# A decoder block on one Trainium2 core: the causal attention's query formed already turned, for two row tiles at a time

## The chip, the core and the metric

The kernel runs on one core of a Trainium2 chip. The metric is the device time of one execution in microseconds (us), given as the median of several runs. A difference of about 0.3% is what a measurement of this kernel can tell from no change.

## What is computed

The input x has 4 batches of 2048 rows of 512 numbers in float32. Three parts follow each other, each with a residual sum and a layer norm: causal self-attention with one head, cross-attention over 154 context rows with 16 heads, and a gated mixture of eight small experts. The change touches only the first part:

```python
scores = jnp.einsum('bqe,bke->bqk', x @ W_qk, x) * SCALE
scores = scores + (kpos - qpos) * alibi_slope[0]
scores = jnp.where(causal, scores, -jnp.inf)
attn = jax.nn.softmax(scores, axis=-1)
v = x @ W_v.T
...
x = _layernorm(x + _L0_attn_ref(x, L0_attn_W_qk, L0_attn_W_v, L0_attn_alibi_slope), axis=-1)
```

## The kernel before, in words

**Two parts.** `attention_part` computes the causal part for all four batches and stores its result x1 in DRAM twice, once in rows and once turned (columns on partitions). `post_part` then does the rest. Neither runs while the other does: between them all engines meet. The change lies wholly in `attention_part`.

**Split products.** Every float32 operand of a product is kept as a high part and a low part. ScalarE (ACT) copies the value rounded into the high tile, and VectorE (DVE) subtracts that from the value into the low tile. `product` (L53 to L58) then issues three matmuls: high by low, low by high, high by high. Each of them loads its own 128x128 stationary block first.

**Row tiles.** A batch has 16 row tiles of 128 rows (`NT`). For row tile i the kernel forms the query `q`, turns it, forms up to four chunks of causal scores against the turned x (`xT`, resident in SBUF), adds the slope bias and takes maxima on DVE, exponentiates on ACT, turns the weights (`pT`), multiplies them with v (`pv`), and finishes the row on DVE with the residual, the layer norm and the transposed copy of x1.

**Order of the work.** `loop_steps` (from L157 on) writes out one list of steps per batch by hand, and every engine walks through the same list and does its share of each step in that order. So an engine that waits in one step holds up its later steps. In row step i the list has scores(i), then the finishing `x1(i-2)`, then `weighted(i-1)`: the weights of the row before are turned and multiplied with v, and other work is put in at four places (`between[0]` after the first turn, `between[1]` after the first chunk of `pv`, `between[2]` after the last chunk but one, `between[3]` at the end). `exps(i)`, the splits of two further tiles of x, and one product go into `between[0]`. With `ahead` a step belongs to the next batch. The list runs once per batch: the first three batches share one hardware loop body (`Fori`, three turns), and a short piece before it ("first") and the last batch ("last") stand apart.

**The query before.** In row step i the query of tile i+1 is formed in `between[0]`: 12 matmuls with x's block stationary and 512 columns of the weight `wqk` moving, into a PSUM bank of the ring `mmp`. ACT copies it, scaled, to `q_row` (L568), which frees the bank. In `between[1]` TensorE (PE) turns it with four 128x128 transposes into a bank of the ring `trp` (L489). ACT takes the high part (L571) and DVE the low part (L644). The scores of tile i+1 wait for that. The ring `mmp` has two banks which query products, v products and `pv` take in turn: a product waits until the product two places before it has been taken out of its bank.

**The v products before.** Row steps 0 to 6 form v of tiles 2i+1 and 2i+2, the first in `between[1]` and the second at the end of the step. There the bank asked for is the one that `pv` has just filled, so PE waits for DVE's `out` (L671), which reads it.

**Finishing a row.** `out` (L671) adds the residual and takes moments. GpSimd (POOL) computes the reciprocal deviation (L421, L423), DVE normalises (`x1`, L681), turns 32x32 blocks into the low tile of `x1T_out` (`xt`, L687), ACT rounds that into the high tile (`xh`, L585), and DVE leaves the rest in the low tile (`xl`, L692). Two pairs of tiles alternate. POOL's queue stores them: it loads the residual rows (L417), waits for the moments, computes the deviation, waits for `x1`, stores the rows (L426), and then stores the turned halves of the row before (L431).

Of the kernel before, what the change touches and what calls it, by code (L numbers as in the profile page):

```python
# [33 lines left out]
Q = 32  # L34
# [94 lines left out]
def attention_part(nc, xT, ident, ready, turned, ctx, fold, x_rows, xT_tiles, wqk_d, wvT_d, slope_d, x1_d):  # L129
# [34 lines left out]
    def loop_steps(more):  # L164


        def turn(i):
            return [step("xt", i)] * (i >= 0)

        def high(i):  # L170
            return [step("xh", i)] * (i >= 0)

        def low(i):
            return [step("xl", i)] * (i >= 0)

        steps = []
        for i in range(NT):
            steps += [step("scores", i, k) for k in range(NCH[i])]
            steps += [step("x1", i - 2)] * (i > 1)
            splits = [step("xT", j) for j in (2 * i + LEAD, 2 * i + LEAD + 1) if j < NT]  # L180
            vs = [[step("v", 2 * i + 1)], [step("v", 2 * i + 2)]] if i < PAIRS else [[], []]
            if i == 0:
                steps += [step("exps", 0), *splits, step("q", 1), *vs[0], step("qT", 1), *vs[1]]
            elif i < NT - 1:
                turned = [*vs[0], step("qT", i + 1)]
                steps += weighted(i - 1, ([step("exps", i), *splits, step("q", i + 1), *turn(i - 2)],
                                          [*turned, *high(i - 2)], [], [*vs[1], *low(i - 2)]))
            else:
                ahead = [[step("xT", j, ahead=True)] if more else [] for j in range(LEAD)]
                steps += weighted(i - 1, ([step("exps", i), step("v", i), *ahead[0], *turn(i - 2)],  # L190
                                          [*ahead[1], *high(i - 2)], [*ahead[2], *low(i - 2)], []))
# [10 lines left out]
    PLANS = {"first": [step("xT", j) for j in range(LEAD)] + [step("q", 0), step("v", 0), step("qT", 0)],  # L202
             "loop": loop_steps(True), "last": loop_steps(False)}

    uses = {"tr": {kind: [s for s in plan if s[0] in ("qT", "pT")] for kind, plan in PLANS.items()},
            "mm": {kind: [s for s in plan if s[0] in ("q", "v") or (s[0] == "pv" and s[-1] == 0)]
# [15 lines left out]
    with ExitStack() as scope:  # L222
# [30 lines left out]
        pT = [split(f"pT{i}", [P, 512]) for i in range(2)]  # L253
        qT = split("qT", [P, C, P])
        q_row = sb("q_row", [P, D])
# [46 lines left out]
        v_full = sem("a_v_full")  # L302
        q_full = sem("a_q_full")
        v_hi = sem("a_v_hi")
        mm_free = [sem(f"a_mm_free{i}") for i in range(2)]
# [67 lines left out]
        def _(pool):  # L373
# [31 lines left out]
            pool.dma_start(ctx["vr_d"].rearrange("b p n -> p b n"), ctx_vr[:].rearrange("p b c n -> p b (c n)")) \  # L405
                .then_inc(c_stored, 16)
            for k, free in enumerate((*stored, *x1T_stored)):
                pool.dma_start(unused[:, k:k + 1], slope_d.broadcast_to([P, 1])).then_inc(free, 16)
            with pool.Fori(0, B) as b:
                for i in range(NT + 1):  # L410
# [17 lines left out]
                    for j in [i - 2] * (i > 1) + [i - 1] * (i == NT):  # L428
                        pool.wait_ge(x1T_ready, b * NT + j + 1)
                        for part in range(2):  # L430
                            pool.dma_start(x1T_d[part][bass.ds(b * (NT // 4) + j // 4, 1), :, j % 4].rearrange("g j p n -> p (g j) n"),  # L431
                                           x1T_out[j % 2][part][:].bitcast(F32).rearrange("p j c n -> p j (c n)")) \
                                .then_inc(x1T_stored[j % 2], 16)
            pool.wait_ge(c_stored, 96)

        @block.tensor
        def _(pe):
# [35 lines left out]
            def body(kind, batch, n):  # L473
                for key in PLANS[kind]:
# [3 lines left out]
                    if what == "q":  # L478
                        pe.wait_ge(xT_lo, b * NT + (FROM_ONE + i + 1))
                        out = taken(pe, "mm", kind, n, key)  # L480
                        for c in range(C):
                            last = product(pe, out[:], [t[:, c, i * P:(i + 1) * P] for t in xT],
                                           [t[:, c, :] for t in wqk], c == 0, c == C - 1)
                        last.then_inc(q_full, 1)
                    elif what == "qT":
                        out_of_bank(pe, "mm", kind, n, ("q", ahead, i))
                        out = taken(pe, "tr", kind, n, key)
                        for c in range(C):
                            last = pe.transpose(out[:, c * P:(c + 1) * P], q_row[:, c * P:(c + 1) * P], ident[:])  # L489
                        last.then_inc(tr_full, 1)  # L490
                    elif what == "scores":
                        if k == 0 and i > 0:
                            out_of_bank(pe, "tr", kind, n, ("qT", False, i))

# [3 lines left out]
                        for c in range(C):  # L498
                            last = product(pe, scores[k][:, 0:w], [t[:, c, :] for t in qT],
                                           [t[:, c, start:start + w] for t in xT], c == 0, c == C - 1)  # L500
# [27 lines left out]
                if kind != "last":  # L528
                    out_of_bank(pe, "tr", kind, n, ("qT", kind == "loop", 0))
                    out_of_bank(pe, "mm", kind, n, ("v", kind == "loop", 0))  # L530
# [4 lines left out]
        def _(act):  # L535
# [13 lines left out]
            def body(kind, batch, n):  # L549
                for key in PLANS[kind]:  # L550
# [13 lines left out]
                    elif what == "q":  # L564

                        act.wait_ge(q_full, b * NT + i + 1)
                        k = bank_of("mm", kind, key)
                        act.activation(q_row[:], mmp[k][:], ACT.Copy, scale=float(D) ** -0.5).then_inc(mm_free[k], 1)  # L568
                    elif what == "qT":
                        act.wait_ge(tr_full, position("tr", kind, n, key) + 1)  # L570
                        act.activation(qT[0][:], trp[bank_of("tr", kind, key)][:].rearrange("p (c n) -> p c n", c=C),  # L571
                                       ACT.Copy).then_inc(tr_hi, 1)
                    elif what == "pT":
# [23 lines left out]
        def _(dve):  # L597
# [25 lines left out]
            def body(kind, batch, n):  # L623
# [3 lines left out]
                for key in PLANS[kind]:  # L627
# [8 lines left out]
                    elif what == "v":  # L636
# [3 lines left out]
                           .then_inc(mm_free[k], 1)  # L640
                    elif what == "qT":
                        k = bank_of("tr", kind, key)
                        dve.wait_ge(tr_hi, position("tr", kind, n, key) + 1)
                        dve.tensor_tensor(qT[1][:], trp[k][:].rearrange("p (c n) -> p c n", c=C),  # L644
                                          qT[0][:].bitcast(F32), ALU.subtract).then_inc(tr_free[k], 1)
                    elif what == "pT":
# [934 lines left out]
```

## Time and profile before

| | us |
|---|---|
| runs | 2664.48, 2669.77, 2672.23 |
| median | 2669.77 |
| profiled execution | 2667.76 |
| its span, first to last instruction | 2666.3 |
| causal part within the span, first query product to last `pv` | about 71 to 1303 |

Times in the profile are microseconds from the start of the span. PE is TensorE's matmul stream and PEld its weight loads. A matmul's shown duration includes its way through the array, which overlaps the next matmul, so the pace of a stream is read from start to start, and not from the durations. An idle time in brackets is that of the engine just before the instruction, with what ended it; "issue" means that no wait which the profile shows ended it. PEclk is the granted TensorE clock: 1.00 is 2.4 GHz and 0.50 is 1.2 GHz.

### The profile page before, as it was taken

Reading aid. Unit: us, or ns where it says so; the run is one execution under the profiler, and the core shown is the slowest. Engines: PE = TensorE matmul, PEld = TensorE weight load, DVE = VectorE, ACT = ScalarE, POOL = GpSimd, SP = SyncE. Lnnn points to the kernel's source line nnn. Section 1 sums busy time; section 2 is a strip of 40 time slices with the busy share of each in tenths; the row PEclk is TensorE's granted clock in tenths of the full one; section 3 lists DMA queues with packets and bytes.
Section 4 is the critical chain, followed back from the end, with each engine's and each line's share of the span. In section 5 each row is a group of like instructions: output and inputs, shape, how many; then the busy total and the mean of one; then the engine's idle time right before and its main releaser. Section 6 shows DMA issues by size and latency. Waiting matters only on the chain.

```text
span 2666.3 us, 46678 instructions
## 1 busy us (share of the span) xinstructions
PE 2526.7 (95%) x14248; PEld 1996.6 (75%) x14248; DVE 1362.1 (51%) x4751; ACT 1227.8 (46%) x3555; POOL 805.0 (30%) x1288
## 2 busy tenths in 40 slices
PE   8899999999999999999768999999999999999997
PEld 4778878888788888788546777777777777777776
DVE  1444345434454445443345666656666655666655
ACT  1322223222232223222277666667666666666652
POOL 2112111111122112111213444444344444444444
PEclk9999999999999999999879999999999999999998
DMA  4321122111222113211612323122323122232101
GB/s 145 107 83 57 47 80 96 59 61 46 86 91 64 48 56 107 68 48 48 173 38 62 74 64 73 43 64 69 73 64 73 38 69 69 64 73 64 48 25 40
DMA packets 129304, 183.81 MB, mean 69 GB/s; under 512 B 11490, under 2 KB 80227, under 8 KB 129124
## 3 DMA queue, kind: packets, MB, share of 16 engines
q1 hardware_dynamic: 102308, 93.80, 14.2%
q0 software_dynamic: 26816, 87.94, 10.1%
q8 instruction: 72, 1.18, 0.2%
q14 instruction: 108, 0.88, 0.1%
HBM read 110.56 MB, written 71.14 MB: 68 GB/s over the span
## 4 chain that ended last, share of the span: by engine, by line
PE 31%; ACT 8%; DVE 7%; issue 4%; POOL 1%; DVEq 0%; ACTq 0%; DMA 0%; POOLq 0%
PE p_mmp L56 6%; PE p_mmp L58 6%; PE p_mmp L57 6%; ACT post_probs L1272 5%; DVE post_probs L1355 3%; PE p_trp L1163 3%; PE p_mmp L1187 2%; PE p_mmp L1185 2%; PE p_scores L1150 2%; PE p_trp L1120 2%; ACT post_qT L1288 1%; PE p_trp L1167 1%; ACT post_hT_hi L1239 1%; PE p_trp L1174 1%; ACT post_pT L1258 1%
## 5 line engine op out<-in xcount | busy, mean ns | idle before, releaser
L1272 ACT ACTIVATE post_probs<-post_probs,post_shift 128x154 f32<-128x154 f32 x1024 | 418.3, 411 | 128.9 <-DVE post_shift L1358 123.1
L580 ACT ACTIVATE attn_pT_hi<-a_trp 128x512 fp32r<-128x512 f32 (+3 forms) x160 | 84.9, 531 | 529.7 <-PE a_trp L507 529.7
L1355 DVE CUSTOM_DVE_ANT_0 post_probs<-p_scores,post_mask_row 128x154 f32<-128x154 f32 x1024 | 253.5, 314 | 65.7 <-PE p_scores L1150 58.9
L56 PE MATMUL scores<-attn_xT_hi,attn_qT_lo 128*128 128x512 f32 (+3 forms) x640 | 230.5, 360 | 9.3 <-issue 4.8
L58 PE MATMUL scores<-attn_xT_hi,attn_qT_hi 128*128 128x512 f32 (+3 forms) x640 | 230.8, 361 | 0.0
L57 PE MATMUL scores<-attn_xT_lo,attn_qT_hi 128*128 128x512 f32 (+3 forms) x640 | 230.5, 360 | 0.0
L56 PE MATMUL a_mmp<-attn_v_hi,attn_pT_lo 128*128 128x512 f32 x544 | 223.2, 410 | 2.2 <-DVE attn_pT_lo L651 2.2
L58 PE MATMUL a_mmp<-attn_v_hi,attn_pT_hi 128*128 128x512 f32 x544 | 214.2, 394 | 0.0
L57 PE MATMUL a_mmp<-attn_v_lo,attn_pT_hi 128*128 128x512 f32 x544 | 213.0, 392 | 0.0
L659 DVE CUSTOM_DVE_ANT_0 attn_probs<-scores,attn_alibi 128x512 f32<-128x512 f32 (+3 forms) x160 | 97.8, 611 | 195.3 <-PE scores L58 189.8
L1272 ACT ACTIVATION_READ_ACCUMULATOR post_probs<-post_probs,post_shift 128x1 f32 x1024 | 192.6, 188 | 0.0
L426 POOL DMA_DIRECT2D x<-attn_res x64 | 37.7, 588 | 457.7 <-DVE attn_res L681 428.7
L421 POOL TENSOR_TENSOR attn_spread<-attn_moments,attn_eps 128x1 f32<-128x1 f32 x64 | 23.1, 361 | 459.9 <-DVE attn_moments L676 459.9
L1163 PEld LDWEIGHTS p_trp<-ident,post_probs 128*128 128x128 f32 x1024 | 121.1, 142 | 50.9 <-issue 40.4
L651 DVE TENSOR_TENSOR attn_pT_lo<-a_trp,attn_pT_hi 128x512 fp32r<-128x512 f32 (+3 forms) x160 | 96.9, 606 | 105.2 <-ACT attn_pT_hi L580 103.5
L1163 PE MATMUL p_trp<-ident,post_probs 128*128 128x128 f32 x1024 | 137.7, 275 | 7.4 <-DVE post_x2T_lo L1334 6.7
L56 PEld LDWEIGHTS scores<-attn_xT_hi,attn_qT_lo 128*128 128x128 f32 x640 | 121.5, 190 | 27.7 <-issue 10.3
L1258 ACT ACTIVATE post_pT<-p_trp 128x512 f32<-128x512 f32 x256 | 135.5, 579 | 4.8 <-PE p_trp L1163 4.8
L57 PEld LDWEIGHTS scores<-attn_xT_lo,attn_qT_hi 128*128 128x128 f32 x640 | 121.6, 190 | 17.3
L58 PEld LDWEIGHTS scores<-attn_xT_hi,attn_qT_hi 128*128 128x128 f32 x640 | 121.7, 190 | 15.6
L563 ACT ACTIVATE attn_v_hi<-a_mmp 128x512 fp32r<-128x512 f32 x64 | 38.2, 597 | 195.0 <-PE a_mmp L58 191.1
L639 DVE TENSOR_TENSOR attn_v_lo<-a_mmp,attn_v_hi 128x512 fp32r<-128x512 f32 x64 | 44.2, 691 | 157.9 <-ACT attn_v_hi L563 157.9
(247 smaller groups left out, 6576.2 us busy)
## 6 DMA issues: line engine op xcount, KB each, us to landing
attn_x_in<-xT_tiles_in SPq DMA_DIRECT2D x64, 256.0 KB, 3.2
attn_res<-x_rows_in POOLq DMA_DIRECT2D x64, 256.0 KB, 3.3
x<-attn_res POOLq DMA_DIRECT2D x64, 256.0 KB, 2.4
x1T_hi<-attn_x1T_hi POOLq DMA_DIRECT2D x64, 256.0 KB, 2.9
x1T_lo<-attn_x1T_lo POOLq DMA_DIRECT2D x64, 256.0 KB, 3.2
post_x1T_hi<-x1T_hi SPq DMA_DIRECT2D x64, 256.0 KB, 5.0
post_x1T_lo<-x1T_lo SPq DMA_DIRECT2D x64, 256.0 KB, 7.2
post_x_res<-x SPq DMA_DIRECT2D x64, 256.0 KB, 2.7
```

The lines of the kernel that those rows point to most:

```text
L56: pe.matmul(out, ll, rh, start=start, stop=False, skip_group_check=skip)
L57: pe.matmul(out, lh, rl, start=False, stop=False, skip_group_check=skip)
L58: return pe.matmul(out, lh, rh, start=False, stop=stop, skip_group_check=skip)
L580: act.activation(pT[m % 2][0][:, 0:w], trp[bank_of("tr", kind, key)][:, 0:w], ACT.Copy) \
L651: dve.tensor_tensor(pT_lo[:, 0:w], trp[k][:, 0:w], pT_hi[:, 0:w].bitcast(F32), ALU.subtract).then_inc(tr_free[k], 1)
L659: dve.tensor_tensor_reduce(probs[i % 2][:, start:start + w], scores[k][:, 0:w], bias[:, at:at + w], 1.0, CUT, ALU.add, ALU.max, chunk_max[ ...
L1120: last = pe.transpose(out[:, c * P:(c + 1) * P], src[:, c * P:(c + 1) * P], ident[:])
L1150: last = pe.matmul(scores[:, r, t2 * CTX:(t2 + 1) * CTX], qT[rows, c, t * P:(t + 1) * P], kT[rows, c, :], start=True, stop=True, skip_grou ...
L1163: last = pe.transpose(out[:, r * P:(r + 1) * P], probs[at % 2][:, 4 * k + r, 0:P], ident[:])
L1258: act.activation(pT[:, 0:4, t * P:(t + 1) * P], trp[k][:].rearrange("p (r n) -> p r n", r=4), ACT.Copy).then_inc(tr_free[k], 1)
L1272: act.activation(head, head, ACT.Exp, bias=shift[:, at % 2, j:j + 1], scale=float(DH) ** -0.5, accum_out=row_sum[:, at % 2, j:j + 1]).then ...
L1355: dve.tensor_tensor_reduce(probs[n % 2][:, j, :], scores[:, j % 4, at:at + CTX], mask_row[:], 1.0, CUT, ALU.add, ALU.max, row_max[:, j:j + ...
```

## The change

A query step now makes two row tiles at a time, already turned: the weight `wqk` is stationary and 256 columns of `xT` move. Half h covers two of the four blocks of 128 features, so it takes 24 matmuls into the two halves of one bank. ACT scales and rounds the bank into `qT`'s high tile, DVE (scale and subtract in one instruction) into its low tile, and that now frees the bank. The four transposes, `q_row` and its copy are gone, and the ring `trp` serves `pT` alone. Both halves of pair (i+1)/2 are made in odd row steps, half 0 in `between[0]` and half 1 in `between[1]`. Even row steps have a v product in `between[0]` in its place, and up to step 4 a second one in `between[1]`; odd steps up to 5 have one v product at their end. The lists of step 0, of the beginning and of the last row step are changed to match.

On POOL the turned halves of row i-2 are stored before POOL waits for `x1` of row i-1 and stores its rows. The high tile of turned x1 has one buffer in place of two, so `xh(i)` on ACT waits until the stores of the turned row before have landed.

```diff
             if i == 0:
-                steps += [step("exps", 0), *splits, step("q", 1), *vs[0], step("qT", 1), *vs[1]]
-            elif i < NT - 1:
-                turned = [*vs[0], step("qT", i + 1)]
-                steps += weighted(i - 1, ([step("exps", i), *splits, step("q", i + 1), *turn(i - 2)],
-                                          [*turned, *high(i - 2)], [], [*vs[1], *low(i - 2)]))
+                steps += [step("exps", 0), *splits, *value(1, 2)]
...
+            elif i % 2:
+                steps += weighted(i - 1, ([step("exps", i), *splits, *query(0, i), *turn(i - 2)],
+                                          [*query(1, i), *high(i - 2)], [],
+                                          [*value(*[3 * (i // 2) + 3] * (i < 6)), *low(i - 2)]))
             else:
+                first, second = (3 * (i // 2) + 1, [3 * (i // 2) + 2]) if i < 6 else (i // 2 + 7, [])
+                steps += weighted(i - 1, ([step("exps", i), *splits, *value(first), *turn(i - 2)],
+                                          [*value(*second), *high(i - 2)], [], low(i - 2)))
         if more:
-            between = [[step(name, 0, ahead=True)] for name in ("q", "qT", "v")] + [[]]
+            between = [[step("q", 0, h, ahead=True) for h in range(2)], [], [step("v", 0, ahead=True)], []]
...
-        x1T_out = [split(f"x1T{i}", [P, 4, C, Q]) for i in range(2)]
+        x1T_high = sb("x1T_hi", [P, 4, C, Q], F32R)
+        x1T_out = [(x1T_high, sb(f"x1T{i}_lo", [P, 4, C, Q], F32R)) for i in range(2)]
...
+                    if i > 1:
+                        store_turned(b, i - 2)
+                    if i > 0:
                         pool.wait_ge(x1_ready, b * NT + i)
                         pool.sem_inc(passed, 1)
                         pool.dma_start(x1_d[bass.ds(b * NT + i - 1, 1)].rearrange("a p n -> p (a n)"),
                                        res[(i - 1) % 2][:]).then_inc(stored[(i - 1) % 2], 16)
...
+                store_turned(b, NT - 1)
...
                     if what == "q":
-                        pe.wait_ge(xT_lo, b * NT + (FROM_ONE + i + 1))
+                        pe.wait_ge(xT_lo, b * NT + (FROM_ONE + 2 * i + 2))
                         out = taken(pe, "mm", kind, n, key)
-                        for c in range(C):
-                            last = product(pe, out[:], [t[:, c, i * P:(i + 1) * P] for t in xT],
-                                           [t[:, c, :] for t in wqk], c == 0, c == C - 1)
+                        for half in range(2):
+                            e = 2 * k + half
+                            for c in range(C):
+                                last = product(pe, out[:, half * 2 * P:(half + 1) * 2 * P],
+                                               [t[:, c, e * P:(e + 1) * P] for t in wqk],
+                                               [t[:, c, 2 * i * P:(2 * i + 2) * P] for t in xT], c == 0, c == C - 1)
                         last.then_inc(q_full, 1)
...
+                        act.activation(qT[0][:, 2 * h:2 * h + 2, :],
+                                       mmp[bank_of("mm", kind, key)][:].rearrange("p (c n) -> p c n", c=2),
+                                       ACT.Copy, scale=float(D) ** -0.5).then_inc(q_hi, 1)
...
                         act.wait_ge(x1t_ready, b * NT + i + 1)
+                        act.wait_ge(x1T_stored[(i + 1) % 2], 32 * (b * (NT // 2) + (i + 1) // 2) + 16)
...
+                        dve.scalar_tensor_tensor(qT[1][:, 2 * h:2 * h + 2, :],
+                                                 mmp[k][:].rearrange("p (c n) -> p c n", c=2), float(D) ** -0.5,
+                                                 qT[0][:, 2 * h:2 * h + 2, :].bitcast(F32),
+                                                 ALU.mult, ALU.subtract).then_inc(mm_free[k], 1)
```

## Rows read from the trace of the kernel before

**Rows 1.** the page, part 1: busy time of each engine over the span

```profile
PE 2526.7 (95%) x14248; PEld 1996.6 (75%) x14248; DVE 1362.1 (51%) x4751; ACT 1227.8 (46%) x3555; POOL 805.0 (30%) x1288
```

**Rows 2.** the windows view, causal part: busy per engine, PEclk, DMA, GB/s

```profile
70.65:1302.70 1232.05, 1205.49 (x5888) 1011.68 (x5888) 540.41 (x1179) 335.35 (x609) 227.18 (x382) 0.99 0.24 73
```

**Rows 3.** the waits view, PE, 60 to 1303: waiter, releaser: us, times, longest

```profile
PE a_mmp L56 <- DVE attn_res L671: 11.7, 8, 1.9
PE scores L56 <- issue: 4.8, 2, 2.5
...
PE a_trp L489 <- ACT attn_q_row L568: 3.0, 2, 1.7
```

**Rows 4.** the timeline, PE, one turn of the query: start us, us

```profile
705.17 0.39 PE L58 MATMUL a_mmp<-attn_wv_hi,attn_xT_hi 128*128 128x512 f32 x1
705.40 0.60 PE L489 MATMUL a_trp<-ident,attn_q_row 128*128 128x128 f32 x4
...
706.07 0.40 PE L57 MATMUL a_mmp<-attn_wv_lo,attn_xT_hi 128*128 128x512 f32 x1
```

**Rows 5.** the timeline, PE, third batch: matmuls of 256, then 512 columns

```profile
708.61 0.28 PE L56 MATMUL scores<-attn_xT_hi,attn_qT_lo 128*128 128x256 f32 x1
...
709.92 0.28 PE L58 MATMUL scores<-attn_xT_hi,attn_qT_hi 128*128 128x256 f32 x1
...
710.38 0.40 PE L57 MATMUL a_mmp<-attn_wqk_lo,attn_xT_hi 128*128 128x512 f32 x1
...
712.66 0.39 PE L58 MATMUL a_mmp<-attn_wqk_hi,attn_xT_hi 128*128 128x512 f32 x1
```

**Rows 6.** groups by line and shape, DVE, 60 to 1303: busy, mean, idle

```profile
L671 DVE SCALAR_TENSOR_TENSOR attn_res<-a_mmp,attn_inv_sum,attn_res 128x512 f32<-128x512 f32 x64 | 48.0, 751 | 106.3 <-PE a_mmp L58 105.5 <-DVE attn_inv_sum L668 0.6
...
L644 DVE TENSOR_TENSOR attn_qT_lo<-a_trp,attn_qT_hi 128x512 fp32r<-128x512 f32 x64 | 44.0, 687 | 82.0 <-ACT attn_qT_hi L571 82.0
```

**Rows 7.** the timeline, ACT, row step 1, third batch: query out of its bank

```profile
713.09 0.60 ACT L568 ACTIVATE attn_q_row<-a_mmp 128x512 f32<-128x512 f32 x1 [0.39 <-PE a_mmp L58]
```

**Rows 8.** the timeline, PE, row step 6 of the third batch

```profile
797.10 0.50 PE L56 MATMUL a_mmp<-attn_wv_hi,attn_xT_lo 128*128 128x512 f32 x1 [1.04 <-DVE attn_res L671]
```

**Rows 9.** the timeline, all engines, where the second batch begins

```profile
389.19 0.55 POOL L423 TENSOR_TENSOR attn_rstd<-attn_spread,attn_minus_half 128x1 f32<-128x1 f32 x1
...
391.10 0.63 ACT L585 ACTIVATE attn_x1T_hi<-attn_x1T_lo 128x512 fp32r<-128x512 f32 x1 [6.30 <-DVE attn_x1T_lo L687]
...
395.29 0.29 DVE L659 CUSTOM_DVE_ANT_0 attn_probs<-scores,attn_alibi 128x128 f32<-128x128 f32 x1 [2.83 <-issue]
...
397.96 0.65 PE L489 MATMUL a_trp<-ident,attn_q_row 128*128 128x128 f32 x4 [1.75 <-ACT attn_q_row L568]
...
398.34 0.69 DVE L639 TENSOR_TENSOR attn_v_lo<-a_mmp,attn_v_hi 128x512 fp32r<-128x512 f32 x1 [0.19 <-ACT attn_v_hi L563]
```

**Rows 10.** the source view of L431, the stores of turned x1

```profile
DMA to landing us min/median/max: 2.8/3.2/8.3
```

**Rows 11.** the windows view, two starts of a batch (PEclk after the five engines)

```profile
389.00:396.00 7.00, 6.84 (x36) 5.77 (x36) 2.40 (x6) 0.82 (x2) 5.09 (x9) 1.00 0.45 136
695.30:702.20 6.90, 6.90 (x23) 5.94 (x24) 2.41 (x6) 1.26 (x4) 4.86 (x8) 0.51 0.54 162
```

**Rows 12.** the timeline, PE, first batch: its first and second scores

```profile
82.88 0.47 PE L56 MATMUL scores<-attn_xT_hi,attn_qT_lo 128*128 128x128 f32 x1 [4.47 <-DVE attn_qT_lo L644]
...
95.31 0.28 PE L56 MATMUL scores<-attn_xT_hi,attn_qT_lo 128*128 128x256 f32 x1
```

**Rows 13.** the timeline, all engines, end of the causal part

```profile
1305.00 0.57 POOL L423 TENSOR_TENSOR attn_rstd<-attn_spread,attn_minus_half 128x1 f32<-128x1 f32 x1
...
1306.93 0.63 ACT L585 ACTIVATE attn_x1T_hi<-attn_x1T_lo 128x512 fp32r<-128x512 f32 x1 [6.93 <-DVE attn_x1T_lo L687]
...
1309.70 0.75 POOL L431 DMA_DIRECT2D x1T_hi<-attn_x1T_hi  x1 [0.78 <-issue]
```

**Rows 14.** the page, part 5: the weight loads of one of the three score matmuls

```profile
L56 PEld LDWEIGHTS scores<-attn_xT_hi,attn_qT_lo 128*128 128x128 f32 x640 | 121.5, 190 | 27.7 <-issue 10.3
```

More of the change, by code:

```diff
@@ L174, in low, with value, query @@
             return [step("xl", i)] * (i >= 0)
+        def value(*at):
+            return [step("v", i) for i in at]
+        def query(h, i):
+            return [step("q", (i + 1) // 2, h)]
         steps = []
@@ L180, in loop_steps @@
             splits = [step("xT", j) for j in (2 * i + LEAD, 2 * i + LEAD + 1) if j < NT]
[L181 removed]
             if i == 0:
[L183 to L191 removed]
+                steps += [step("exps", 0), *splits, *value(1, 2)]
+            elif i == NT - 1:
+                ahead = [[step("xT", j, ahead=True)] if more else [] for j in range(LEAD)]
+                steps += weighted(i - 1, ([step("exps", i), *value(i), *ahead[0], *turn(i - 2)],
+                                          [*ahead[1], *high(i - 2)], [*ahead[2], *low(i - 2)], []))
+            elif i % 2:
+                steps += weighted(i - 1, ([step("exps", i), *splits, *query(0, i), *turn(i - 2)],
+                                          [*query(1, i), *high(i - 2)], [],
+                                          [*value(*[3 * (i // 2) + 3] * (i < 6)), *low(i - 2)]))
+            else:
+                first, second = (3 * (i // 2) + 1, [3 * (i // 2) + 2]) if i < 6 else (i // 2 + 7, [])
+                steps += weighted(i - 1, ([step("exps", i), *splits, *value(first), *turn(i - 2)],
+                                          [*value(*second), *high(i - 2)], [], low(i - 2)))
         if more:
[L193 removed]
+            between = [[step("q", 0, h, ahead=True) for h in range(2)], [], [step("v", 0, ahead=True)], []]
         else:
@@ L201, in attention_part @@
     KINDS = {"first": 1, "loop": B - 1, "last": 1}
-    PLANS = {"first": [step("xT", j) for j in range(LEAD)] + [step("q", 0), step("v", 0), step("qT", 0)],
+    PLANS = {"first": [step("xT", j) for j in range(LEAD)] + [step("q", 0, 0), step("q", 0, 1), step("v", 0)],
              "loop": loop_steps(True), "last": loop_steps(False)}
-    uses = {"tr": {kind: [s for s in plan if s[0] in ("qT", "pT")] for kind, plan in PLANS.items()},
+    uses = {"tr": {kind: [s for s in plan if s[0] == "pT"] for kind, plan in PLANS.items()},
             "mm": {kind: [s for s in plan if s[0] in ("q", "v") or (s[0] == "pv" and s[-1] == 0)]
@@ L303, in attention_part @@
         q_full = sem("a_q_full")
+        q_hi = sem("a_q_hi")
         v_hi = sem("a_v_hi")
@@ L406, in _, with store_turned @@
                 .then_inc(c_stored, 16)
+            def store_turned(b, j):
+                pool.wait_ge(x1T_ready, b * NT + j + 1)
+                for part in range(2):
+                    pool.dma_start(x1T_d[part][bass.ds(b * (NT // 4) + j // 4, 1), :, j % 4].rearrange("g j p n -> p (g j) n"),
+                                   x1T_out[j % 2][part][:].bitcast(F32).rearrange("p j c n -> p j (c n)")) \
+                        .then_inc(x1T_stored[j % 2], 16)
             for k, free in enumerate((*stored, *x1T_stored)):
@@ L427, in _ @@
                                        res[(i - 1) % 2][:]).then_inc(stored[(i - 1) % 2], 16)
[L428 to L433, printed above, removed]
+                store_turned(b, NT - 1)
             pool.wait_ge(c_stored, 96)
@@ L478, in body @@
                     if what == "q":
-                        pe.wait_ge(xT_lo, b * NT + (FROM_ONE + i + 1))
+                        pe.wait_ge(xT_lo, b * NT + (FROM_ONE + 2 * i + 2))
                         out = taken(pe, "mm", kind, n, key)
-                        for c in range(C):
-                            last = product(pe, out[:], [t[:, c, i * P:(i + 1) * P] for t in xT],
-                                           [t[:, c, :] for t in wqk], c == 0, c == C - 1)
-                        last.then_inc(q_full, 1)
[L485 to L490, printed above, removed]
+                        for half in range(2):
[4 more added lines that the diff above has]
+                                               [t[:, c, 2 * i * P:(2 * i + 2) * P] for t in xT], c == 0, c == C - 1)
+                        last.then_inc(q_full, 1)
                     elif what == "scores":
-                        if k == 0 and i > 0:
-                            out_of_bank(pe, "tr", kind, n, ("qT", False, i))
+                        if k == 0 and i > 0 and i % 2 == 0:
+                            for h in range(2):
+                                out_of_bank(pe, "mm", kind, n, ("q", False, i // 2, h))
                         earlier = CUM[i - 1] + k + 1 if i > 0 and k < NCH[i - 1] else 0
@@ L498, in body @@
                         for c in range(C):
-                            last = product(pe, scores[k][:, 0:w], [t[:, c, :] for t in qT],
+                            last = product(pe, scores[k][:, 0:w], [t[:, c, i % 2 * P:(i % 2 + 1) * P] for t in qT],
                                            [t[:, c, start:start + w] for t in xT], c == 0, c == C - 1)
@@ L528, in body @@
                 if kind != "last":
-                    out_of_bank(pe, "tr", kind, n, ("qT", kind == "loop", 0))
+                    for h in range(2):
+                        out_of_bank(pe, "mm", kind, n, ("q", kind == "loop", 0, h))
                     out_of_bank(pe, "mm", kind, n, ("v", kind == "loop", 0))
@@ L564, in body @@
                     elif what == "q":
[L566 to L572, printed above, removed]
+                        h = part[0]
+                        act.wait_ge(q_full, b * NT + 2 * i + h + 1)
+                        act.activation(qT[0][:, 2 * h:2 * h + 2, :],
+                                       mmp[bank_of("mm", kind, key)][:].rearrange("p (c n) -> p c n", c=2),
+                                       ACT.Copy, scale=float(D) ** -0.5).then_inc(q_hi, 1)
                     elif what == "pT":
@@ L640, in body @@
                            .then_inc(mm_free[k], 1)
[L641 to L645, printed above, removed]
+                    elif what == "q":
+                        k, h = bank_of("mm", kind, key), part[0]
+                        dve.wait_ge(q_hi, b * NT + 2 * i + h + 1)
+                        dve.scalar_tensor_tensor(qT[1][:, 2 * h:2 * h + 2, :],
+                                                 mmp[k][:].rearrange("p (c n) -> p c n", c=2), float(D) ** -0.5,
+                                                 qT[0][:, 2 * h:2 * h + 2, :].bitcast(F32),
+                                                 ALU.mult, ALU.subtract).then_inc(mm_free[k], 1)
                     elif what == "pT":
```

3 lines of the change are left out of this document (1 added, 2 removed).

## The prediction

> **What bounds the kernel now.** I read the page first: PE is busy 95% of the span, far ahead of the others [rows 1]. The change touches only the causal part, so I cut that out in the windows view: PE is busy for 1205.5 of 1232 us, DVE for 540 and ACT for 335 [rows 2]. PE sets the time there, and what the change is worth is PE time: matmuls added or removed, and waits of PE that come or go. The waits view of PE has few: 11.7 us in 8 waits for DVE's `out`, 4.8 us in 2 jumps back to the loop's start, 3.0 us in 2 waits for `q_row` [rows 3]. A matmul's duration overlaps the next one, so the pace of each kind comes from starts in the timeline.
>
> **The transposes go.** From one v matmul at 705.17 to the one that is two places on at 706.07 there are 0.90 us with the four transposes between [rows 4]. Two v matmuls at 0.228 us would take 0.46. One turn thus costs 0.44 us of PE, and there are 64: 28.4 us less. They also end the waits for `q_row` (counted below). ACT loses 64 copies of about 0.60 us [rows 7], DVE's 64 instructions become the form that lasts 751 ns in place of 687 [rows 6]; both engines stand idle for over half of this part, so neither counts except where a wait is named below.
>
> **Narrower query matmuls.** Eleven intervals of the 256-column score matmuls take 1.31 us, 0.119 each; ten of the 512-column query matmuls take 2.28 us, 0.228 each [rows 5]. A pair of row tiles took 24 x 0.228 = 5.47 us and now takes 48 x 0.119 = 5.71 us: 0.24 more, 7.7 us over 32 pairs. The score matmul is the nearest row: same stationary block, same split, a load for each. The Trainium skill ("TensorE: Matmul & The Clock Gate", section "Back-to-back issue gap") gives a matmul its columns at 2.4 GHz plus 2.5 ns; by it the pair would grow by 0.06 us only, and the sum below would be 5.7 us lower. The trace disagrees at both widths, and I take the trace.
>
> **The v products move.** The 11.7 us of waits for `out` stand in row steps 5 and 6, where a short last `pv` chunk is followed by a v product that wants its bank; the longest is 1.9 us, step 6 of the third batch has 1.04 [rows 3, 8]. Step 6 now has its v product in `between[0]` and nothing at the end, so its four waits go: 11.7 - 4 x 1.9 = 4.1 us less. Step 5 still has one at the end, behind the same `out`, and keeps its wait.
>
> **Banks come free later.** Before, ACT's copy alone freed a query's bank; now DVE must read it too. In row step 1 half 1 wants the bank of half 0, and only `pv(0)`, three matmuls or 0.68 us, lies between. The last query matmul started at 712.66 [rows 5]; ACT began at 713.09 and needs 0.60 [rows 7]; with DVE's 0.75 [rows 6] and 0.1 for the hand-overs the bank is free at 714.5, while PE is done with `pv(0)` at 712.66 + 0.23 + 0.68 = 713.6. That is 0.9 us, against 0.1 before: 0.8 more in each of four batches, 3.2 us. In step 2 two v products share a bank in the same way behind six matmuls (1.37 us): 0.2 each, 0.9 in all. From step 3 on `pv` is longer than this. Together 4.1 us; bounds 0 (DVE's pass hidden) and 8 (twice that, if DVE is behind).
>
> **POOL's order and the single high tile.** Within a batch, turned row j is stored at the end of row step j+2 and `xh(j+1)` comes after the scores and two products of the next step, at least 36 matmuls of 0.228 us or 8.2 us later, while a store lands in 3.2 us (at most 8.3) [rows 10]; I cost this at nothing. Those products hide it; without them ACT would wait some 4 us in each step. The row store waits about 1.5 us longer behind the turned halves; its buffer is needed a row step later, so nothing too. Where a batch ends, the cover is missing. POOL finishes the last deviation at 389.74 [rows 9] and only then starts the stores of turned row 14: high at about 390.0, low 0.75 later (one issue lasts that long [rows 13]), landed 3.2 us on, at 394.0. `xh(15)` on ACT, which ran at 391.10, would start at about 394.1, 3.0 later. Behind it stand `xl(15)` on DVE and the next batch's first maxima, and behind those on ACT the exponentials, two x splits and the v copies. PE ran dry at 396.2 (the turn at 397.96 less 1.75 idle). Now the maxima of scores(0) move from 395.29 to 398.3, and scores(1), which wants that bank, starts at 398.7 instead of 396.2: 2.5 us. After 1.43 us of scores(1), half 0 wants the bank of the first v product. It was freed at 399.03; less the 0.57 us of `q_row`, plus 3.0, that is 401.4: another 1.2 us. So 3.7 us here, about 3.5 at the fourth batch's start, and 0.5 at the third's, where the first products run at half clock and end later: 7.7 us, of which the 3.0 of the `q_row` waits were there before. For x tiles 5 and 6, loaded 3 us later, I add an estimated 1.5. Net 6.2 us more; bounds 0 (the stores land before they are wanted) and 19 (8.3 us to land at each start).
>
> **First batch and end.** Scores(0) of the first batch stood idle 4.47 us at 82.88 for the turned query's low part [rows 12]. Now v(0) follows both halves and hides their splits: PE, dry at 78.41, gets 2.86 us for a second half, 0.6 for waiting on a second x tile, and loses 0.44 of transposes, so scores(0) starts at 81.4: 1.5 us earlier. From 82.88 to 95.31 lie 12.4 us [rows 12] for work of about 9.9 at full pace; without the idle stretch ahead the slow start should not be: 2.5 us. Together 4.0 less; bounds 0 and 5. At the causal part's end all engines meet after POOL's last store. The deviation ends at 1305.57, turned row 14 lands at 1305.57 + 0.25 + 0.75 + 3.2 = 1309.8, `xh(15)` moves from 1306.93 to there, and POOL's last pair of stores from 1309.70 to about 1311.4 [rows 13]: 1.7 us more.
>
> **Sum.** -28.4 + 7.7 - 4.1 + 4.1 + 6.2 - 4.0 + 1.7 = -16.8 us. The profiled execution took 2667.8 us, the median of the runs is 2.0 above it; so 2651.0 against the one, 2653.0 against the other.
>
> **Rival 1: the batch starts take back most of it.** After an idle stretch of 2.5 us (the longer of the two jumps [rows 3]) the granted clock stood at 0.51 for the 6.9 us from 695.3; after the shorter one, from 389, at 1.00 [rows 11]. New idle stretches of 2.5 us at two batch starts may each bring such a slow stretch, which loses half of 6.9 us: 6.9 us in all. A landing 2.5 us beyond the median at both adds 5. Then the gain is 5 us: 2665. For it speaks that the stores meet other loads there; against it that the one slow start shows fewer waits, since slow matmuls hide the late splits. The Trainium skill (same page, section "Why this matters for your kernels") says that idle gaps between bursts return the array to its lower clock; the trace agrees at one of these two starts.
>
> **Rival 2: slower, because the query is paced by its weight loads.** Its matmuls double from 768 (64 times 12) to 1536 (32 times 48), each with its own load, and a load lasts 0.190 us on the mean [rows 14]. If the 24 in a row of each half fall to that pace, a pair takes 9.12 us, 3.65 more than before: 117 in place of 7.7, and the time is 2762. It decides from a pace of 0.130 us, where the 16.8 us are used up (0.011 x 1536); above 0.135 the kernel is slower by over 0.3%. Against it: the score matmuls load for each matmul as well and keep 0.119. For it: the trace shows that pace over 12 at most.
>
> **The numbers.** My forecast has 0.74, rival 1 has 0.20, rival 2 has 0.06. A difference under 0.3%, 8 us, cannot be told from no change; the forecast lies beyond that, rival 1 within it, rival 2 on the slow side. The predicted time is 2653. The low end takes the batch starts and the later banks as free (10.3 us less, 2643), rounded to 2644; the high end is rival 1, 2665. Rival 2 is left out.
>
> **What would show it.** In the profile after: no transposes of `q_row`; 512 query matmuls on each of the three lines, with starts 0.119 us apart; waits for `out` at about 7.6 us in 4; new PE waits of about 0.9 us in row step 1 for DVE's low part of the query; at the second and fourth batch's start 3.5 us of PE waiting, behind an `xh` that a store's landing releases. A causal part that is not 15 us shorter, with these rows as said, would make the mechanism wrong; a query pace above 0.13 the sum.

## The result, and the profile after

The kernel after takes 2637.17 us (median of four runs, 2635.54 to 2637.63), the kernel before 2669.12 beside it: a ratio of 0.9879, 95% interval 0.9865 to 0.9892. That is 32 us less, twice the forecast 16.8, and below the low end of the range, 2644. The profiled execution took 2635.54 us, with a span of 2634.0.

**The causal part did about what was forecast.** The windows view of the kernel after, over the causal part (columns as in [rows 2]; the stretch runs from the first query product to the end of the last `pv`):

```profile
71.50:1284.60 1213.10, 1183.36 (x6400) 1024.45 (x6400) 537.48 (x1179) 304.41 (x545) 228.17 (x382) 0.99 0.25 75
```

1213.1 us stand here where [rows 2] have 1232.1, and PE is busy for 22 us less. To the first product of the second part it loses 2 us more than before (the jump over the meeting of all engines). From the first scores to that product it is 1215.1 us against 1231.8; the scores start 0.7 later (83.59 for 82.88), so the second part begins at 1298.7 in place of 1314.6: 15.9 us earlier.

**The other half came from code that the change does not touch.** The second part lasts from that product to the end of the span. The windows view, of the kernel before and then of the kernel after:

```profile
1314.60:2666.30 1351.70, 1262.80 (x8192) 956.35 (x8192) 804.06 (x3539) 880.56 (x2928) 557.91 (x881) 0.98 0.24 61
```

```profile
1298.70:2634.00 1335.30, 1257.17 (x8192) 957.17 (x8192) 816.33 (x3539) 879.40 (x2928) 557.54 (x881) 0.98 0.25 61
```

The same 8192 matmuls, 3539 DVE and 2928 ACT instructions take 16.4 us less, at the same granted clock. The difference is in DVE's idle time at one place, the first DVE instruction of the second part's hardware loop of 13 turns. The timeline of DVE, three turns of the kernel before, and two of the kernel after at the same point of the loop:

```profile
1551.71 0.20 DVE L1364 RECIPROCAL post_inv_sum<-post_row_sum 128x8 f32<-128x8 f32 x1 [3.60 <-issue]
...
1632.64 0.20 DVE L1364 RECIPROCAL post_inv_sum<-post_row_sum 128x8 f32<-128x8 f32 x1 [3.63 <-issue]
...
1713.11 0.20 DVE L1364 RECIPROCAL post_inv_sum<-post_row_sum 128x8 f32<-128x8 f32 x1 [3.19 <-issue]
```

```profile
1611.94 0.20 DVE L1378 RECIPROCAL post_inv_sum<-post_row_sum 128x8 f32<-128x8 f32 x1 [0.84 <-ACT post_probs L1286]
...
1691.25 0.20 DVE L1378 RECIPROCAL post_inv_sum<-post_row_sum 128x8 f32<-128x8 f32 x1 [0.84 <-ACT post_probs L1286]
```

Before, DVE stands still for over 3 us and nothing that the profile shows holds it ("issue"); after, it waits 0.84 us for ACT. A turn takes 80.93 and 80.47 us before, 79.31 after. The waits view of DVE of the kernel before, 1400 to 2500 (waiter, releaser: us, times, longest), counts 12 such stops, as many as a loop of 13 turns has jumps back; in the kernel after it has no such row:

```profile
DVE post_inv_sum L1364 <- issue: 41.1, 12, 3.8
```

The queue rows of the two pages (packets, MB, share) say what the stop is, before and then after:

```profile
q14 instruction: 108, 0.88, 0.1%
```

```profile
q14 instruction: 44, 0.36, 0.0%
```

Sixty-four transfers of instructions are gone, of 8.2 KB each (8192 bytes in the trace's records of this queue). In these records the kernel before has five transfers in each turn, 60 of the 64 for the 12 jumps back, and one of the five starts while DVE stands still (at 1549.3, 1630.7 and 1711.1 us for the three stops above); the kernel after has none from 1521 to 2491 us. So before, the body of DVE's loop is fetched anew in each turn; after, it is not. How that reaches PE, the waits view of PE shows (kernel before, 1400 to 2440, some 13 turns: waiter, releaser: us, times, longest):

```profile
PE p_trp L1167 <- ACT post_pT L1258: 7.9, 26, 1.1
...
PE p_mmp L1185 <- DVE post_x L1377: 4.3, 12, 0.4
PE p_mmp L56 <- DVE post_x L1377: 3.4, 7, 0.6
```

In the kernel after, over the same length (1384 to 2424), the two waits for DVE's `post_x` are gone, and that for `post_pT` is shorter:

```profile
PE p_trp L1181 <- ACT post_pT L1272: 6.9, 15, 1.1
```

That names 8.7 of the 16.4 us; the rest was not followed to single waits.

**The rows that answer to those of before.** The waits view of PE in the kernel after, 70 to 1300:

```profile
PE p_mmp L56 <- PEq L231: 14.1, 1, 14.1
PE a_mmp L56 <- DVE attn_res L685: 6.9, 4, 1.7
PE a_mmp L56 <- DVE attn_qT_lo L656: 6.6, 4, 3.2
PE scores L56 <- issue: 5.0, 2, 2.7
PE a_mmp L56 <- DVE attn_v_lo L651: 4.4, 3, 1.5
PE a_mmp L56 <- DVE attn_xT_lo L645: 3.7, 1, 3.7
PE scores L56 <- DVE attn_chunk_max L673: 2.6, 2, 1.7
...
PE scores L56 <- DVE attn_v_lo L651: 1.8, 1, 1.8
```

Against [rows 3], the wait for `out` (now L685) is down from 8 times to 4, `q_row` is gone, and new are the second half's wait for the low part of the first (L656) and two waits at the starts of batches (L651 with 4.4 us, L673). The first line is the wait at the part's end, where all engines meet; the last is that of the first scores. The timeline of PE in row step 1 of the second batch shows the pace of the new query:

```profile
401.65 0.28 PE L57 MATMUL a_mmp<-attn_xT_lo,attn_wqk_hi 128*128 128x256 f32 x1
...
404.41 0.40 PE L56 MATMUL a_mmp<-attn_wv_hi,attn_xT_lo 128*128 128x512 f32 x1
```

From 401.65 to 404.41 lie 23 intervals: 0.120 us each, where the forecast had 0.119.

### The profile page after: what moved, and what is told of

Its sections match the earlier page's. It is cut to its first block, busy times and chain, and to the rows that moved or that the text cites. A ratio compares the mean times of both kernels' runs of the same rounds, so it can differ in the third digit from the quotient of the medians.

```text
span 2634.0 us, 47285 instructions
## 1 busy us (share of the span) xinstructions
PE 2499.5 (95%) x14760; PEld 2010.4 (76%) x14760; DVE 1372.1 (52%) x4751; ACT 1195.7 (45%) x3491; POOL 806.3 (31%) x1288
## 4 chain that ended last, share of the span: by engine, by line
PE 40%; ACT 5%; DVE 3%; issue 2%; POOL 1%; DMA 0%; ACTq 0%; DVEq 0%; POOLq 0%
PE p_mmp L56 9%; PE p_mmp L58 8%; PE p_mmp L57 8%; PE p_trp L1177 3%; ACT post_probs L1286 3%; PE p_mmp L1201 3%; PE p_mmp L1199 2%; PE p_scores L1164 2%; PE p_trp L1134 2%; DVE post_probs L1369 1%; PE p_trp L1188 1%; PE p_trp L1181 1%; ACT post_hT_hi L1253 1%; ACT post_qT L1302 1%; DVE post_hT_lo L1348 1%
## 5 line engine op out<-in xcount | busy, mean ns | idle before, releaser
L673 DVE CUSTOM_DVE_ANT_0 attn_probs<-scores,attn_alibi 128x512 f32<-128x512 f32 (+3 forms) x160 | 97.8, 611 | 191.9 <-PE scores L58 186.5
L56 PE MATMUL a_mmp<-attn_xT_hi,attn_wqk_lo 128*128 128x256 f32 x512 | 149.0, 291 | 14.6 <-DVE attn_qT_lo L656 6.6
L58 PE MATMUL a_mmp<-attn_xT_hi,attn_wqk_hi 128*128 128x256 f32 x512 | 146.2, 285 | 0.0
L57 PE MATMUL a_mmp<-attn_xT_lo,attn_wqk_hi 128*128 128x256 f32 x512 | 146.0, 285 | 0.0
```

Source lines behind the costliest of these rows:

```text
L56: pe.matmul(out, ll, rh, start=start, stop=False, skip_group_check=skip)
L57: pe.matmul(out, lh, rl, start=False, stop=False, skip_group_check=skip)
L58: return pe.matmul(out, lh, rh, start=False, stop=stop, skip_group_check=skip)
L673: dve.tensor_tensor_reduce(probs[i % 2][:, start:start + w], scores[k][:, 0:w], bias[:, at:at + w], 1.0, CUT, ALU.add, ALU.max, chunk_max[ ...
```

## The experiments

All were run beside the kernel before; ratios are against it, and 0.9879 is that of the kernel after. Its median was 2669.12, 2667.00 and 2666.07 us on the three occasions, so a difference between two versions of different occasions is uncertain by some 3 us. The first question was whether the second part's gain comes from where DVE's loop lies in its program. The change leaves the number of DVE's working instructions alone, but shortens DVE's program ahead of that loop by 55 instructions, 54 of them register arithmetic. The loop has 346 instructions. (Both are counted in the two programs as built; no profile shows them.) The experiments move it with increments of a semaphore that nothing waits for.

**Moved by 100 in the kernel before.**

```diff
+        unused_sem = sem("unused")
...
             dve.sem_inc(x2_ready, FROM_ONE)
+            for _ in range(100):
+                dve.sem_inc(unused_sem, 1)
             iterations(dve, body)
```

> The kernel before with 100 semaphore increments on DVE ahead of the second part's loop, which nobody waits for. Theory A: the 16 us that the second part lost without being touched come from where DVE's loop body lies in its instruction stream; before it stops 3.4 us at every one of the 13 turns. The increments move the loop body, so the stops go and the time falls from 2669 to about 2653, with turns of 79.3 us in place of 80.7. Theory B: the second part is faster because the tiles of the changed first part lie elsewhere, or because of what the first part leaves behind; then 100 idle increments give nothing or cost up to 5 us: 2669 to 2674, turns of 80.7 us.

Measured 2666.26 us, 0.9996 (0.9987 to 1.0006): no gain. Theory A's 2653 was missed, and theory B's case of no gain fits. The stops stayed (waits view of DVE, 1400 to 2500), with all 108 packets on the instruction queue:

```profile
DVE post_inv_sum L1365 <- issue: 39.9, 12, 3.6
```

So either theory A was wrong or this place is as bad as the old one. The next two ask the same of the kernel after.

**Moved by 56 and by 40 in the kernel after.** The same edit with `range(56)` and `range(40)`.

> The changed kernel with 56 such increments, which puts DVE's loop of the second part back to where it was in the kernel before (55 instructions were saved on DVE, one more for certainty). Theory A: the stops of 3.4 us come back at every turn, 80.7 us a turn, about 2653. Theory B: 2637, 79.3 us a turn.

> The same with 40 increments. Theory A, if it is a block border that the loop's end crosses and not the count of instructions: no change, 2637 and turns of 79.3 us. A rival A2, that every instruction ahead costs something at each turn: a part of the 16 us, 2645 to 2650. Theory B: 2637.

Measured 2654.51 us, 0.9955 (0.9938 to 0.9972), and 2652.71 us, 0.9951 (0.9934 to 0.9968). In both, increments that run once bring the stops back and cost 16 to 17 us by the medians. With 56 that is theory A's number; with 40 none of the three numbers came. Waits view of DVE, 1400 to 2500, with 56 and then with 40:

```profile
DVE post_inv_sum L1379 <- issue: 41.0, 12, 4.0
```

```profile
DVE post_inv_sum L1379 <- issue: 40.6, 12, 4.0
```

The second part lasts 1352.9 us with 56 (1335.3 without), the causal part 1215.9 (1215.1). Two explanations were left: a place that is good or bad, or increments that are costly wherever they stand. The next pair moves both kernels' loops to one place, that of the kernel after plus 128: 73 in the kernel before (128 less the 55), 128 in the kernel after. That one transfer holds 128 instructions, so that this place should be as good, was a guess that no run shows by itself.

**Moved by 73 in the kernel before.** The edit above with `range(73)`.

> The kernel before with 73 idle increments ahead of DVE's loop in the second part, which puts that loop 128 instructions behind its place in the kernel after. Theory (the place of the loop in DVE's program decides whether it is fetched anew at each turn, in steps of 128 instructions): DVE's stops at the loop's start go, the instruction queue shows under 60 packets, a turn of the second part takes 79.3 us in place of about 80.6, and the time is 2651 to 2653, against 2667 before, with the causal part as it was (1232 us). Rival (the second part gained from something that the change did in the causal part, such as where its data or its DMAs ended up): the turns stay at about 80.6 us and the time at 2667.

Measured 2649.27 us, 0.9936 (0.9919 to 0.9953): 16.8 us less than the kernel before beside it (2666.07), by 73 instructions that do nothing. The windows view over its second part, and its instruction queue:

```profile
1313.60:2646.50 1332.90, 1256.01 (x8192) 956.61 (x8192) 815.72 (x3539) 879.27 (x2928) 557.45 (x881) 0.98 0.25 61
```

```profile
q14 instruction: 48, 0.39, 0.0%
```

No row of `post_inv_sum` has "issue" as its releaser any more, and a turn takes 79.2 us. Its causal part is as before, 1232.2 us. The rival, that something in the causal part made the second part faster, falls.

**Moved by 128 in the kernel after.** `range(128)`.

> The kernel after with 128 idle increments ahead of the same loop: it stands 128 instructions later, so by the theory at a place that is as good. Theory: turns of 79.3 us, no stops, 2637 to 2642 (the increments themselves run once and cost at most some us). Rival (any increments there cost 16 us, as the 56 and the 40 did): 2653.

Measured 2639.80 us, 0.9898 (0.9881 to 0.9914): within the expected 2637 to 2642, with turns of 79.3 us and 45 packets. So it is the place that counts and not that there are increments.

**The cost of a turn, doubled.** In the kernel before:

```diff
-                        for c in range(C):
+                        for c in [*range(C), *range(C)]:
```

(the four transposes of each `q_row` are issued twice).

> The kernel before with the four transposes of each turned query issued twice. Theory (a turn costs PE 0.44 us in the open, 64 of them): 2667 + 28 = 2695, all of it in the causal part. Rival (the transposes lie beside waits that PE has anyway, so taking them out gave little and the gain came from elsewhere): under 2677.

Measured 2691.10 us, 1.0092 (1.0075 to 1.0108): 25.0 us more, 0.39 us for each of 64 turns. The causal part is 25.3 us longer (1257.1), the second part within 1.4 us of before. So the transposes lay in the open, at about 0.4 us for the four of a turn.

**POOL's order undone.** In the kernel after, x1's rows are again stored ahead of the turned halves, with the one high tile kept:

```diff
-                    if i > 1:
-                        store_turned(b, i - 2)
                     if i > 0:
...
+                    if i > 1:
+                        store_turned(b, i - 2)
```

> The changed kernel with POOL's order of before: rows stored ahead of the turned halves, with the one high tile kept. Theory: where a batch ends, the stores of turned row 14 start about 1.4 us later, so the high part of row 15 on ACT, which waits for their landing, starts 1.4 us later, and with it PE after three batch starts and at the part's end: 4 to 6 us more, about 2642. Rival: the landing of the stores is not what ACT and PE wait for at these places; then 2637.

Measured 2650.12 us, 0.9940 (0.9923 to 0.9957): 13 us more than the kernel after, and more than expected; all of it in the causal part (1227.9 us). The waits view of ACT, 60 to 1310, of this kernel, and then of the kernel after (70 to 1300):

```profile
ACT attn_x1T_hi L597 <- DMA x1T_lo<-attn_x1T_lo: 124.7, 31, 11.5
```

```profile
ACT attn_x1T_hi L597 <- DMA x1T_lo<-attn_x1T_lo: 37.0, 5, 9.4
```

With the turned stores behind the wait for `x1`, ACT's `xh` waits for a landing in 31 places and not in 5. The most that one place cost PE is in the last batch (timelines of ACT and PE):

```profile
1273.22 0.63 ACT L597 ACTIVATE attn_x1T_hi<-attn_x1T_lo 128x512 fp32r<-128x512 f32 x1 [8.54 <-DMA x1T_lo<-attn_x1T_lo]
...
1275.11 0.79 PE L56 MATMUL a_mmp<-attn_v_hi,attn_pT_lo 128*128 128x512 f32 x1 [4.83 <-DVE attn_pT_lo L665]
```

`xh` holds up the `pT_hi` behind it on ACT, and PE stands 4.83 us. So the order on POOL and the single tile belong together: the tile without the order takes back 13 us of the 15.9 that the causal part had gained. With the order, 5 waits of `xh` are left, and the next experiment takes out those at the ends of batches.

**A place of its own for the last high part.** Of `xh`'s 5 waits that are left, four stand at the ends of batches, which the sum priced at 6.2 and 1.7 us. In the kernel after, row tile 15's high part goes to columns of `probs[0]` that row 14's weights no longer need then:

```diff
+        spare = probs[0][:, 3 * D:4 * D].bitcast(F32R).rearrange("p (j c n) -> p j c n", j=4, c=C)
+        def turned_parts(i):
+            return (spare if i == NT - 1 else x1T_high[:]), x1T_out[i % 2][1][:]
...
-                        act.wait_ge(x1T_stored[(i + 1) % 2], 32 * (b * (NT // 2) + (i + 1) // 2) + 16)
+                        if i == 0:
+                            act.wait_ge(x1T_stored[0], 32 * (b * (NT // 2)) + 16)
+                        elif i < NT - 1:
+                            act.wait_ge(x1T_stored[(i + 1) % 2], 32 * (b * (NT // 2) + (i + 1) // 2) + 16)
...
```

> The kernel after, with a place of its own for the high part of the turned x1 of row tile 15, so that ACT's last rounding of a batch no longer waits for the stores of tile 14 to land. Theory (the sum's term for the batch starts: this wait holds up the next batch's maxima, and through them PE): the rounding of tile 15 comes about 3 us earlier at three batch starts and at the end, PE's waits there shrink by about 2 us each, and the time is 2628 to 2632. Rival (those waits are hidden by the v copies and maxima that are late anyway): 2636 to 2638.

Measured 2624.81 us, 0.9840 (0.9824 to 0.9857): 41 us less than the kernel before beside it, and 12 less than the kernel after by the medians (10 by the ratios and by the profiled spans, 2624.0 against 2634.0). It is the fastest version here, and beyond the expected 2628 to 2632. The second batch's start in the kernel after (timelines of ACT, DVE and PE):

```profile
388.63 0.63 ACT L597 ACTIVATE attn_x1T_hi<-attn_x1T_lo 128x512 fp32r<-128x512 f32 x1 [9.38 <-DMA x1T_lo<-attn_x1T_lo]
...
392.87 0.29 DVE L673 CUSTOM_DVE_ANT_0 attn_probs<-scores,attn_alibi 128x128 f32<-128x128 f32 x1 [2.89 <-issue]
...
393.23 0.38 PE L56 MATMUL scores<-attn_xT_hi,attn_qT_lo 128*128 128x256 f32 x1 [0.98 <-DVE attn_chunk_max L673]
...
396.48 0.36 PE L56 MATMUL a_mmp<-attn_xT_hi,attn_wqk_lo 128*128 128x256 f32 x1 [1.46 <-DVE attn_v_lo L651]
```

And the same rows of ACT and DVE with the place of its own (the tile is named `attn_probs` there):

```profile
385.26 0.63 ACT L605 ACTIVATE attn_probs<-attn_x1T_lo 128x512 fp32r<-128x512 f32 x1 [6.32 <-DVE attn_x1T_lo L709]
...
389.51 0.29 DVE L681 CUSTOM_DVE_ANT_0 attn_probs<-scores,attn_alibi 128x128 f32<-128x128 f32 x1 [2.89 <-issue]
```

Both come 3.4 us earlier, and PE's two waits of 0.98 and 1.46 us at this start are gone. The causal part is 1208.1 us against 1215.1, 7.0 less; the remaining 3 to 5 us of the difference lie outside it. The second part lasts 1332.6 us against 1335.3, but second parts without the stops lay between 1332.6 and 1337.9 us here, so that remainder is not put down to the edit.

## Why the prediction was wrong, and where it was right

**The step that failed** is the first one: "The change touches only the causal part, so I cut that out in the windows view". The sum goes over the causal part alone and leaves the second part at nothing, because its code is the same. The second part gave 16.4 us of the 32. The profile of before had it in view: a DVE instruction with 41.1 us of idle time in 12 stops and "issue" as their releaser, and 108 packets on an instruction queue. The change shortened DVE's program, the loop behind came to lie 55 instructions earlier, and its body no longer had to be fetched at each of 12 jumps back. The kernel before with 73 idle increments shows that gain without the change (16.8 us), the kernel after with 40 or 56 shows the change without the gain (2652.71 and 2654.51 us, beside the forecast 2653.0). A second part that gains was no rival in the prediction; the range held only cases of the causal part.

The Trainium skill ("Runtime: NRT & Kernel Launch", section "Instruction fetch mechanics") says that a taken branch whose target is not in the two pages of instructions at hand has to fetch it before it can go on. The rows agree where the stops are: the stop stands at the loop's first instruction and goes with the transfers. The page gives blocks of 16 KiB; the transfers on this queue have 8.2 KB, those on the other instruction queue of the same profile 16.4 (q8: 72 packets, 1.18 MB).

Which places are good is settled for six only: at four DVE stops (those of the kernel before, of it with 100, of the kernel after with 40 and with 56), at two it does not (that of the kernel after, and the one 128 further on, in two kernels). That fits a body of 346 instructions that has to lie within three stretches of 128 and not within four. Where the borders lie was inferred from these same runs, and why four would be too many no run shows: it is no more than a fit.

**The causal part, term by term.**
- Transposes, -28.4: held in the main. Doubled they cost 25.0 us, 0.39 for each turn and not 0.44. Taking them out was not run by itself. The windows views allow a rough estimate: PE is busy for 22.1 us less in the causal part ([rows 2] and the view above), although the query's pace added 9, so about 30 went with the transposes.
- Query pace, +7.7: held. 0.120 us, 5.76 us for a pair in place of 5.71, so some 9 us in all. Rival 2, which needed 0.130, did not come about: over 24 matmuls in a row nothing falls to the 0.190 us of a weight load. The Trainium skill's figure that the prediction set against the trace is, in the section named there ("TensorE: Matmul & The Clock Gate", section "Back-to-back issue gap"), the gap of a matmul by itself, and the section says that it counts too little at small widths when weights are loaded in between; the prediction left that out.
- v products moved, -4.1: held, 11.7 us in 8 waits to 6.9 in 4, which is 4.8.
- Banks free later, +4.1: the place was right, the size low. The second half's wait is 6.6 us in 4. In the first batch PE waits 0.81 us there (forecast 0.9); in the others 1.17, 1.41 and 3.24. With the place of its own it is 0.81 in the second and third batch too, so there the rest came from the batch's start; 3.12 of the fourth stay, and were not followed.
- Batch starts, +6.2: the mechanism was right, as the experiment with a place of its own shows: `xh(15)` at 388.63 behind a landing, 3.4 us later than with that place (forecast 3.0), the maxima at 392.87, then the first scores' bank, then `v_lo`. PE waits 2.4 us at the second start, 1.5 at the third and 3.1 at the fourth: 7.0 in all, where the sum had 3.7, 0.5 and 3.5, or 7.7 before it took off the `q_row` waits. The 1.5 us that it added for two x tiles show in no wait of PE. Removing the wait gave 7.0 us in the causal part, where the sum had 7.9 for the starts and the end together.
- First batch, -4.0: wrong in both steps. The first scores start at 83.59 and not at 81.4, since PE waits 1.76 us for DVE's `v_lo`; splits that I took as hidden behind v(0) are what it waits for there. Nor did the slow start go: from the first scores to the second, at 92.09, are 8.50 us for some 6.8 of work at full pace, 1.7 too many where there had been 2.5, and the granted clock over 12.5 us from the first scores is 0.86, before 0.80. The term's arithmetic was off as well: it set the second half's 2.86 us against the gain, though a pair's 48 matmuls are already in the query's pace. By its own premises the term was -6.4, and the whole sum -19.2. Measured are about -2.9: 2.7 of idle time and 0.8 of slow pace less, and 0.6 more before the first product (3.66 for 3.06).
- End, +1.7: the first product of the second part comes 14.1 us after its wait begins, 11.9 before: 2.2.

The errors of single terms were up to 3 us and of both signs, and the slip in the first batch's term made up for some of them. That the total, 15.9, came so near the 16.8 is in part luck.

**Rival 1**, that the batch starts take the gain back, did not happen: starts cost about what they cost in the sum. Two of them run for 6.9 us at a mean clock of 0.75 (windows view of the kernel after, columns as in [rows 11]):

```profile
383.60:390.50 6.90, 6.90 (x30) 5.75 (x31) 1.95 (x3) 0.63 (x1) 2.63 (x4) 0.75 0.37 116
687.40:694.30 6.90, 6.90 (x29) 5.78 (x30) 1.95 (x3) 0.63 (x1) 2.45 (x5) 0.75 0.38 118
```

Before, one of the two stood at 0.51 and the other at 1.00 [rows 11]. Two quarters lost are as much as one half, so at these two starts together the clock cost the same in both kernels.

## What to carry to other kernels

Cut the whole span into its parts before you sum, and hold each part's loops to account, also those that the change does not touch: an edit that adds or removes instructions ahead of a hardware loop moves the loop in its engine's program. Where a loop's first instruction on an engine has idle time with "issue" as its releaser in every turn, and the instruction queue shows packets by the dozen, try a number of idle instructions ahead of it; here 73 of them were worth as much as the change's own part, while 100 gave nothing. A buffer that is given up (the second high tile) has to be followed to the places where the work that covers its reuse is missing, here the ends of batches.

## What the runs showed that I had not expected

A jump back costs DVE about 3.4 us of standing still where its loop has to be fetched (41.1 us in 12), with five transfers of 8.2 KB in each turn, and makes the turn 1.2 to 1.6 us longer; the same loop 55 instructions earlier in the program has no such stop. Moving it from there by 40 instructions already brings the stop back, moving it by 128 does not. And a 256-column matmul of split float32 keeps 0.120 us from start to start over 24 in a row, each with a weight load of its own.
